# Turned attention probabilities through a scratch in DRAM, in a decoder layer on one core

## The diff under test

`pT` is now stored whole to a scratch tensor in DRAM with one DMA (128 rows of 1536 floats, 786 KB, the columns that pad 77 to 96 included), and loaded back into `prT` with three DMAs, one for each block of context rows, instead of twelve DMAs from SBUF to SBUF. The turn of the next tile waits for that store instead of the arrival in `prT`. On the SyncE queue the store stands before the store of `x2T`, the loads behind it; the load of `x1T` waits for `av_done`, so that everything behind it does. Besides: `x1T` of tile 0 is loaded one chunk earlier and `d_bv` three tiles before the end; in the mixer the turn of rows stands behind the residual; in the last tiles the output projection stands before the turn of slots; in the combine VectorE's iteration for the reciprocal root of the layernorm is replaced by Ln and Exp on ScalarE, with a preload of their table.

```diff
@@ cross_rows
-    PROBS_IN = 16 * QUADS * SBLOCKS
+    PROBS_IN = 16 * SBLOCKS
     def load_x1T(sp, t, u):
-        wait_later(sp, s["q_done"], t - 1)
+        if known(t, *range(4)):
+            wait_later(sp, s["q_done"], t - 1)
+        else:
+            sp.wait_ge(s["av_done"], t - 3)
-    def move_probs(sp, t):
+    def store_probs(sp, t):
         sp.wait_ge(s["pT_done"], t + 1)
-        wait_later(sp, s["av_done"], t)
+        sp.dma_start(io["probs"][bass.ds(t * P, P), :], pT[:].rearrange("p j h t -> p (j h t)")).then_inc(s["pT_stored"], 16)
+    def load_probs(sp, t):
+        if known(t, *range(TILES)):
+            wait_later(sp, s["av_done"], t)
+        sp.wait_ge(s["pT_stored"], 16 * (t + 1))
+        src = io["probs"][bass.ds(t * P, P), :].rearrange("(i f) (j n) -> j f i n", i=QUADS, j=SBLOCKS)
         for j in range(SBLOCKS):
             n = min(QUAD, CTX - j * QUAD)
-            for i in range(QUADS):
-                sp.dma_start(prT[j * QUAD:j * QUAD + n, i, :, :], pT[i * QUAD:i * QUAD + n, j, :, :]).then_inc(s["prT_in"], 16)
+            sp.dma_start(prT[j * QUAD:j * QUAD + n, :, :, :].rearrange("p i h t -> p i (h t)"), src[j, 0:n, :, :]).then_inc(s["prT_in"], 16)
     def turn_probs(dve, t):
         dve.wait_ge(s["normed"], t + 1)
-        wait_later(dve, s["prT_in"], PROBS_IN * t)
+        wait_later(dve, s["pT_stored"], 16 * t)
@@ block.sync, chunks of the mixer
+                if c == END - 2:
+                    sp.wait_ge(first["x1T_stored"], 16 * QUADS * BATCH)
+                    load_x1T(sp, 0, 0)
                 if c == END - 1:
 ...
-                    load_x1T(sp, 0, 0)
@@ block.sync, step of a tile
                 if before(t, 1):
                     store_x2(sp, t - 1, 1 - u)
+                if ahead(t, 1):
+                    store_probs(sp, t + 1)
+                if before(t, 1):
                     store_x2T(sp, t - 1)
                 if ahead(t, 1):
-                    move_probs(sp, t + 1)
+                    load_probs(sp, t + 1)
 ...
+                if known(t, LAST - 3):
+                    slots["fetch_value_bias"](sp)
@@ block.tensor, step of a tile
+                if known(t, LAST - 2, LAST - 1):
+                    project_out(pe, t)
                 if before(t, 2):
                     turn_slots(pe, t - 2)
-                project_out(pe, t)
+                if not known(t, LAST - 2, LAST - 1):
+                    project_out(pe, t)
@@ block.vector, chunks of the mixer
+                first["residual"](dve, c)
                 if c >= 2:
                     first["turn_rows"](dve, c - 2)
-                first["residual"](dve, c)
@@ block.gpsimd
             tiles(pool, step)
+            pool.wait_ge(s["sc_done"], TILES)
             slots["spread_bias"](pool)
@@ combine_parts
     def factors(dve, i, u):
-        norm_factors(nc, dve, s["ln_step"], LN_STEPS * i, T2, stats[u])
-        nc.vector.scalar_tensor_tensor(stats[u][:, :, 11:12], stats[u][:, :, 6:7], -1.0, stats[u][:, :, 9:10], ALU.mult, ALU.mult).then_inc(s["stats_done"], 1)
+        dve.wait_ge(s["ln_step"], i + 1)
+        nc.vector.memset(stats[u][:, :, 8:9], EPS)
+        for j in range(T2):
+            last = nc.vector.bn_aggr(stats[u][:, j, 6:8], stats[u][:, j, 0:6])
+        last.then_inc(s["agg_done"], 1)
     def normalise(act, i, u, half):
-        act.wait_ge(s["stats_done"], i + 1)
+        act.wait_ge(s["agg_done"], i + 1)
+        nc.scalar.activation(minus_mean, mean, ACT.Copy, scale=-1.0)
+        nc.scalar.activation(log_var, var, ACT.Ln, bias=eps[:, 0, :]).then_inc(s["ln_act"], 1)
+        act.wait_ge(s["ln_act"], LN_ACT * i + 1)
+        nc.scalar.activation(rstd, log_var, ACT.Exp, scale=-0.5).then_inc(s["ln_act"], 1)
+        act.wait_ge(s["ln_act"], LN_ACT * i + 2)
+        for j in range(T2):
+            last = nc.scalar.activation(shift_by[:, j, :], minus_mean[:, j, :], ACT.Copy, scale=rstd[:, j, :])
+        last.then_inc(s["ln_act"], 1)
@@ combine_parts, activate
+        nc.scalar.preload_act_table_set("natural_log_exp_and_others")
```

More of the change, by code:

```diff
@@ L986, in cross_rows @@
     s = st.sems("ob_in", "q_done", "qT_done", "sc_done", "masked", "top_done", "shifted", "exp_done",
-                "den_done", "rden_done", "normed", "pT_done", "prT_in", "av_done", "yT_done", "o_done", "x1b_done",
+                "den_done", "rden_done", "normed", "pT_done", "pT_stored", "prT_in", "av_done", "yT_done", "o_done", "x1b_done",
                 "res_done", "parts_done", "agg_done", "ln_act", "x2_done", "x2_turned", "x2T_stored", "last_turned", "x2T_done",
@@ L1360, in _ @@
             load_x1T(sp, 3, 1)
-            move_probs(sp, 0)
+            store_probs(sp, 0)
+            load_probs(sp, 0)
             first["store"](sp, END - 2)
@@ L1860, in fetch_half_unit, with fetch_value_bias @@
         fetch_half(sp, io, half_unit[:], half_in, HALF_AT // UNITS, HALF_AT % UNITS, 1)
+    def fetch_value_bias(sp):
+        sp.dma_start(dbv[:], io["d_bv"]).then_inc(s["dbv_in"], 16)
     def fetch_rows(sp):
-        sp.dma_start(dbv[:], io["d_bv"]).then_inc(s["dbv_in"], 16)
         sp.dma_start(rows, io["slot_rows"][:, 0:4, :]).then_inc(s["rows_in"], 16)
@@ L2198, in take_values @@
                                            ALU.mult, ALU.add).then_inc(s["vo_out"], 1)
-    return dict(fetch_half_unit=fetch_half_unit, wait_ring=wait_ring, fetch_extra=fetch_extra, fetch_rows=fetch_rows, fetch_biases=fetch_biases, stream=stream, spread_bias=spread_bias, constants=constants,
+    return dict(fetch_half_unit=fetch_half_unit, fetch_value_bias=fetch_value_bias, wait_ring=wait_ring, fetch_extra=fetch_extra, fetch_rows=fetch_rows, fetch_biases=fetch_biases, stream=stream, spread_bias=spread_bias, constants=constants,
                 clear=clear, turn_token=turn_token, output_bias=output_bias, multiply=multiply, value_outputs=value_outputs,
@@ L2231, in combine_parts @@
     xr = [room.sb([P, T2, D]) for i in range(2)]
-    stats = [room.sb([P, T2, 12]) for i in range(2)]
+    stats = [room.sb([P, T2, 13]) for i in range(2)]
     out = [room.sb([P, T2, D]) for i in range(2)]
@@ L2236, in combine_parts @@
     s = st.sems("sc_done", "sc_out", "top_done", "shifted", "exp_done", "den_done", "rden_done", "normed", "pr_turned", "prT_done",
-                "o_done", "res_done", "ln_step", "stats_done", "out_done", "last_done", "last_tokens")
+                "o_done", "res_done", "ln_step", "agg_done", "ln_act", "out_done", "last_done", "last_tokens")
     stored = st.pair("stored")
@@ L2240, in combine_parts @@
     LAST = STEPS - 1
+    LN_ACT = 3
     out_v = io["out"].rearrange("(t p) n -> p t n", p=P)
@@ L2332, in factors @@
     def factors(dve, i, u):
-        norm_factors(nc, dve, s["ln_step"], LN_STEPS * i, T2, stats[u])
-        nc.vector.scalar_tensor_tensor(stats[u][:, :, 11:12], stats[u][:, :, 6:7], -1.0, stats[u][:, :, 9:10], ALU.mult, ALU.mult).then_inc(s["stats_done"], 1)
+        dve.wait_ge(s["ln_step"], i + 1)
[3 more added lines that the diff above has]
+        last.then_inc(s["agg_done"], 1)
     def scale_last(dve, u):
-        dve.wait_ge(s["stats_done"], STEPS)
+        dve.wait_ge(s["ln_act"], LN_ACT * STEPS - 1)
         dve.wait_ge(stored[u], 16 * (STEPS // 2 - 1))
@@ L2351, in normalise @@
     def normalise(act, i, u, half):
-        act.wait_ge(s["stats_done"], i + 1)
+        mean, var, eps, rstd, log_var, shift_by, minus_mean = (stats[u][:, :, n:n + 1] for n in range(6, 13))
+        act.wait_ge(s["agg_done"], i + 1)
[7 more added lines that the diff above has]
+        last.then_inc(s["ln_act"], 1)
+        act.wait_ge(s["ln_act"], LN_ACT * i + 3)
         wait_later(act, stored[u], 16 * half)
@@ L2611 @@
     io["x1T"] = nc.dram_tensor("scratch_x1T", [TOKENS, D], F32).ap()
+    io["probs"] = nc.dram_tensor("scratch_probs", [TOKENS, SBLOCKS * HEADS * QUAD], F32).ap()
     io["x2"] = nc.dram_tensor("scratch_x2", [TOKENS, D], F32).ap()
```

## The program it belongs to

```python
x = _layernorm(x + attn(x, W_in, conv_w, conv_b, A_param, dt_bias, W_out))   # chunked state-space mixer
x = _layernorm(x + xattn(x, ctx, q_w, ..., o_b))                             # cross-attention, 77 rows of context
x = _layernorm(x + ffn(x, slot_query, ...))                                  # slots, 16 experts, combine

def xattn(x, context, ...):            # x (2, 2048, 512), context (2, 77, 512), 16 heads of 32
    q, k, v = x @ q_w + q_b, context @ k_w + k_b, context @ v_w + v_b
    att = softmax(where(causal, q k^T / sqrt(32), -inf))
    return (att @ v) @ o_w + o_b
def ffn(x, ...):                       # 16 slots per sequence
    o = q + mha(q, x, x, d_*)          # slots attend to all tokens
    o = o + expert_mlp(layernorm(o))   # one expert per slot: silu(h W1) * silu(h Wg) @ W2
    return mha(x, o, o, c_*)           # tokens attend to slots ("combine")
```

## The kernel as it stood

| | us |
|---|---|
| median of 3 runs | 1599.2 (1592.55 to 1602.01) |
| profiled execution, its own time | 1607.49 |
| its span | 1605.4 |
| PE busy in the span | 1358.8 (85%) |
| DVE busy | 806.1 (50%) |
| PE busy from 400 to 1000 us | 502.0 of 600 |
| granted clock from 500 to 600, 600 to 700, 700 to 800 us | 0.83, 0.90, 0.88 |

### One profiled run, no edit

The page is one execution under the profiler, slowest core; times in us unless marked ns, Lnnn a source line. Parts: engine busy times, 40 slices in busy tenths (PEclk is TensorE's granted clock), DMA queues, the critical chain, the costliest instruction groups (busy, mean ns, idle before and its releaser), DMA issues.

```text
span 1605.4 us, 26682 instructions
## 1 busy us (share of the span) xinstructions
PE 1358.8 (85%) x10085; PEld 814.0 (51%) x10085; DVE 806.1 (50%) x1866; ACT 407.3 (25%) x998; POOL 218.3 (14%) x182
## 2 busy tenths in 40 slices
PE   7999999999787779988889977887667677679997
PEld 4777767767655556666566755422111111115553
DVE  0757667777667657665666763300000000003998
ACT  2333443433133223333333332100000000001333
POOL 1111111001031111211212121000000000001221
PEclk9999999999997889888998988988887878879999
DMA  9433324423444674456554437899999999995573
GB/s 350 139 122 106 98 77 116 112 79 100 112 113 124 184 224 117 124 165 203 157 138 126 116 95 236 322 405 417 425 426 427 426 424 429 427 422 213 183 234 121
DMA packets 131141, 354.56 MB, mean 221 GB/s; under 512 B 19227, under 2 KB 56731, under 8 KB 113000
## 3 DMA queue, kind: packets, MB, share of 16 engines
q1 hardware_dynamic: 128744, 338.62, 60.3%
q10 hardware_dynamic: 2304, 14.68, 2.7%
HBM read 290.85 MB, written 42.21 MB: 207 GB/s over the span
## 4 chain that ended last, share of the span: by engine, by line
PE 31%; DMA 25%; DVE 17%; SPq 13%; issue 6%; ACT 3%; POOL 0%; DVEq 0%; ACTq 0%; POOLq 0%
DMA all_ring<-in_e_Wg 20%; SPq L1035 10%; PE mix_scores L1782 4%; PE mxw_bank L184 4%; DMA all_space<-all_more 4%; PE mxw_bank L1047 3%; SPq L697 3%; DVE all_ring L254 3%; PE mxw_bank L1083 3%; PE mxw_bank L1111 3%; PE mxw_bank L2263 2%; PE mix_scores L1805 2%; DVE all_ring L612 1%; ACT all_ring L203 1%; DVE all_more L874 1%
## 5 line engine op out<-in xcount | busy, mean ns | idle before, releaser
L1782 PE MATMUL mix_scores<-all_ring,all_space 128*32 128x512 f32 x968 | 148.7, 709 | 77.4 <-DMA all_ring<-in_e_Wg 41.3
L1832 DVE TENSOR_TENSOR all_space<-all_space 128x512 f32<-128x512 f32 x16 | 11.1, 694 | 378.5 <-ACT all_space L1841 378.5
L184 PE MATMUL mxw_bank<-all_ring,all_space 128*128 128x256 f32 x768 | 178.6, 386 | 1.6 <-DMA all_space<-in_WinT 1.6
L184 PEld LDWEIGHTS mxw_bank<-all_ring,all_space 128*128 128x128 f32 x768 | 144.4, 191 | 33.0 <-issue 10.8
L1302 POOL TENSOR_TENSOR all_space<-all_space,all_more 128x1232 f32<-128x1232 f32 x32 | 72.6, 2269 | 423.9 <-DVE all_more L1217 423.9
L1805 PE MATMUL mix_scores<-all_ring,all_space 128*32 128x512 f32 x480 | 114.2, 748 | 10.2 <-DVE all_space L1835 10.2
L1841 ACT ACTIVATE all_space<-mix_scores 128x512 f32<-128x512 f32 x32 | 19.1, 597 | 407.9 <-PE mix_scores L1791 407.9
L1782 PEld LDWEIGHTS mix_scores<-all_ring,all_space 128*32 128x32 f32 x968 | 31.0, 119 | 177.4 <-DMA all_ring<-in_e_Wg 69.7
L1083 PE MATMUL mxw_bank<-all_space 128*128 128x512 f32 x248 | 118.8, 624 | 1.4 <-ACT all_space L1195 1.4
L254 DVE SCALAR_TENSOR_TENSOR all_ring<-all_ring,all_space 128x256 f32<-128x256 f32 x192 | 84.4, 481 | 54.0 <-ACT all_ring L203 51.7
L809 PE MATMUL mix_scores<-all_space,all_ring 128*128 128x512 f32 x240 | 105.4, 592 | 0.0
(11 more groups left out here) (319 smaller groups left out, 2102.2 us busy)
## 6 DMA issues: line engine op xcount, KB each, us to landing
all_ring<-in_e_W SPq DMA_DIRECT2D x55, 2048.0 KB, 24.8
all_ring<-in_e_Wg SPq DMA_DIRECT2D x28, 2048.0 KB, 26.2
all_space<-all_more SPq DMA_DIRECT2D x256, 64.0 KB
all_ring<-in_xT SPq DMA_DIRECT2D x8, 1024.0 KB, 9.1
all_ring<-scratch_rates SPq DMA_DIRECT2D x64, 128.0 KB, 4.5
all_z<-in_x SPq DMA_DIRECT2D x16, 512.0 KB, 5.3
scratch_x1T<-all_more SPq DMA_DIRECT2D x128, 64.0 KB, 1.8
all_space<-scratch_x SPq DMA_DIRECT2D x32, 256.0 KB, 3.1
```

The source lines that it names most:

```text
L184: last = nc.tensor.matmul(bank[:, i * BT:(i + 1) * BT], hold["win"][:, k, m * P:(m + 1) * P], hold["xT"][b % 2][:, k, :], start=(k == 0), ...
L1782: last = nc.tensor.matmul(bank[w][q * ROWS:(q + 1) * ROWS, :], hm[u][:, k, :], weights[k % 2][:, q * FQ:(q + 1) * FQ], start=(k == 0), sto ...
```

## Measured

The edit saved 5.5% of the run time.

The kernel after takes 1512.6 us (1505.3 to 1515.6, four runs) against 1600.4 us before (1592.6 to 1602.0): a ratio of 0.945, 95% interval 0.941 to 0.950. Run once more later, unchanged, it gave 0.944 (0.942 to 0.947). All experiments were timed on chips where before took 1607 to 1610 us, so they are compared by ratios, and by stages of their profiles.

A forecast was written before the change was run, and what follows sets the result against it. In the cross-attention tiles TensorE was taken as nearly the limit, waiting for late probabilities. From 1599 us, minus 40 (tiles), 6 (combine) and 4 (mixer order, early loads, end of tiles) gave 1549 us, range 1518 to 1582.

The forecast's parts named there:

- the term of 40 us for these tiles: Cross-attention tiles: most of TensorE's 62.0 us wait for the turned probabilities should go, minus 40 us.
- The queue's row of issues limits, and the round trip fits: Cross-attention tiles: twelve copies occupy the issuing queue 8.70 us; store and three loads take about 11, under TensorE's 13.8 us.
- TensorE needs 15.75 us a tile: Cross-attention tiles: one tile's pieces on TensorE take 15.75 us, 13.8 of them after the weighing of values.
- The gain is at most the wait that TensorE shows, 62.0 us, of which 40 go: Cross-attention tiles: TensorE waits 62.0 us for the turned probabilities; most of it should go, minus 40 us.
- pT is free early, so the turn runs ahead of the weighing: Cross-attention tiles: pT is free once stored, so VectorE's turn of probabilities runs ahead of the weighing.
- Prefetches leave a wait: Cross-attention tiles where a weight prefetch fills the DMA engines: some 2 us of wait stay.
- The stream of expert weights behind the tiles gives nothing back: Weight stream after the tiles: bound by DMA, it starts earlier by the tiles' gain and gives nothing back.
- Mixer's order, early load and the end together 4 us: Reordered mixer turn, early loads and the end of the tiles: minus 4 us together.
- Combine 6 us: Combine: VectorE loses its factors, so the tail shortens by about 6 us, less the ACT chain replacing them.

## Afterwards

### Why the prediction was wrong

The forecast was 1549 us, 1518 to 1582, faster: the direction was right, the size too small. The kernel took 1512.6 us, 88 us less than before where 50 were forecast. The main cause of the gain is the row of twelve DMA issues on SyncE's queue, which is gone. Twelve copies took 8.3 to 8.9 us to issue, and with x2T's stores and loads on the same queue they set the pace of the attention tiles: in a tile without prefetch the stores of x2T began 3.6 us behind the weighing of values, the copies followed 2.0 us later, and the next weighing began 1.4 us behind their last issue, a period of 15.3 us. One store and three loads take 1.6 us of issues. The tiles of the cross-attention went from 529.0 to 454.5 us. With this route alone in the kernel before they took 461.3 us (whole time 0.956 of before), and with the twelve copies put back into the new kernel 533.1 us.

The step that failed is the term of 40 us for these tiles, which measured 74.5. It was taken from the 62.0 us that TensorE waits for the probabilities, and TensorE's own work, read as 15.75 us a tile, was held to stay as it was. It shrank too, to 13.2 us in a tile: over the stage TensorE was idle for 40.0 us less and busy for 34.5 us less, together the 74.5.

**The queue's row of issues limits, and the round trip fits: right.** The prediction put the trip through DRAM at 11 us; in a tile without prefetch it took at most 10.0. In most tiles without prefetch TensorE no longer waits for the probabilities. Three loads made twelve, with store and bytes unchanged, cost 65 us in the tiles (519.3 against 454.5).

**TensorE needs 15.75 us a tile: wrong.** The figure was read from a tile whose matmuls came just behind a 4.69 us wait, at a granted clock of 0.52 for their first 5.5 us. There the weighing took 1.93 us and the slot scores 3.68; at the full clock they take 1.08 and 2.05. The real need is 13.2 us, the period of most tiles after. The number of the old period to set against it was also not taken: 31 periods in 529 us are 17.1 us, so the room was up to 3.9 us a tile, 120 us. What was used is 2.4 us a tile.

**The gain is at most the wait that TensorE shows, 62.0 us, of which 40 go: wrong.** TensorE's time without work in the tiles did fall by 40.0 us, but that this equals the forecast is luck: its wait for the probabilities fell by 48.0 us, from 62.0 to 14.0, and the one for x2T grew from 5.8 to 15.7. What the prediction put at nothing is that its busy time fell by 34.5 us too, because most of the work behind the waits no longer ran at 1.2 GHz (granted clock over the stage 0.95 instead of 0.88). This does not make the clock the cause of the long tiles. When TensorE was kept at work through seven of the old waits with five spare matmuls, its work behind them ran at full clock, yet the tiles shortened by only 6.8 us in the profile, and the whole time by 6 to 15 us. The slower matmuls were mostly hidden in a loop that ran through the queue, the copies' landing and VectorE. Once the loop went, wait and slow work went together.

**pT is free early, so the turn runs ahead of the weighing: wrong, without harm.** VectorE still turns behind the sums of the slots, at 651.4 us where the weighing began at 650.0. With the release put back to the arrival in prT the ratio was 0.942, like the new kernel's 0.944.

**Prefetches leave a wait: right in kind, too small.** Some 2 us were forecast for such tiles. Five of them now take 18.4 to 24.2 us where others take 13.2, and TensorE waits there for x2T (15.7 us in all) as well as for the probabilities (14.0).

**The stream of expert weights behind the tiles gives nothing back: right.** It took 482.8 us before and 481.1 after.

**Mixer's order, early load and the end together 4 us: too small.** The first weighing comes 14.4 us earlier. In 13 chunks of the mixer TensorE waited 1.2 to 1.4 us for VectorE, 15.6 us in all, and it waited 6.4 us for the x1T of tile 0; both could be read in the profile before and were not. With the mixer's old order in the new kernel the first weighing came at 446.5 us, with the late load at 450.8, with both new at 440.1, with both old at 454.5. The two work together: a faster mixer only reaches a late load sooner (the wait for it was 8.7 us then), and even now it gives part back in a wait of 2.8 us for the x1T of tile 2 and the slow matmuls behind it.

**Combine 6 us: right in kind.** It was 3.6 us. With the factors back on VectorE the combine took 138.8 instead of 135.5 us. VectorE was 83% busy before, but TensorE was 93% busy and set the pace to its last scores, so only the tail shrank.

The terms: the tiles -74.5 instead of -40, the mixer and the weight stream -14.4 - 1.7 instead of -4, the combine -3.6 instead of -6; together -94.2 in the profiled spans and -88 in the medians.

### What to carry to other kernels

Take a stage's gain from its period and from the work of its busiest engine at the full clock, not from the waits of that engine; read that work in a stretch where nothing was waited for, since a tile just behind a wait shows it too long. Count the DMA issues of one queue in one turn of a loop and multiply by their time: here twelve issues of 64 or 26 KB cost 8.3 us while one of 768 KB costs 0.35, and 2.2 times the bytes, through DRAM and back, were much cheaper than eight more issues. When two parts act ahead of the same wait, test them together and apart: here the faster mixer alone brought 3.7 us, since TensorE then waited 8.7 us instead of 6.4 for a load that came late, and both together 14.4.

### What the runs showed of the hardware that was not expected

- An SBUF-to-SBUF copy of 64 KB held SyncE's queue 0.59 us (median), a store of 768 KB from SBUF to DRAM 0.35, a load of 256 KB from DRAM 0.34, and one of 64 KB or 26 KB from DRAM, twelve of them a tile, 0.36. With the gaps twelve copies took 8.3 us to issue and twelve loads about 6. The last row of a tile's copies, 26 KB each, took 0.74 to 0.85 us apiece.
- The store of 768 KB landed in 4.0 us, hardly later than one of 256 KB (3.8 us before the change). The round trip by DRAM moves about 2.2 times the bytes of the direct copies and raised the stage's rate from 148 to 225 GB/s; in the tiles without a prefetch TensorE and not the DMA was the limit (13.26 us busy of 13.36).
- Issues on two queues ran side by side (six in 4.23 us and six in 4.54 us from the same instant); splitting the twelve copies over two queues gave 43 to 58 us in the tiles. The Trainium skill, DMA: Bandwidth & Descriptors, section Issuing engines are not separate DMA queues, says that starting DMAs on several engines saves only the sequencer's time, "which is usually small relative to the DMA itself". The first half agrees. The second does not hold for the row of twelve here: 8.3 us of issues against 1.4 us from the last issue to the weighing that needs the data.
- Moving four prefetches of 2 MB behind the load that they had delayed moved the wait to the next transfer (x2T 15.7 to 6.1 us, probabilities 14.0 to 20.1) and left the stage at 453.9 us.
